# Two GNN and attention layers on one core: adj loads ahead of the packs, relu one step later, two copies between engines swapped

**Profile.** How to read it: one execution, slowest core, us unless ns; L and a number is a source line. 1 busy time by engine, 2 the same in 40 slices (tenths; PEclk the granted TensorE clock), 3 DMA queues, 4 the chain that set the end, 5 groups by cost and what they waited for, 6 DMA issues and landing times.

```text
span 2261.1 us, 42446 instructions
## 1 busy us (share of the span) xinstructions
PE 2137.0 (95%) x14627; PEld 1688.9 (75%) x14627; DVE 1581.3 (70%) x4012; ACT 1571.9 (70%) x3509; POOL 301.7 (13%) x659
## 2 busy tenths in 40 slices
PE   6999998689999999999999999999999999999996
PEld 5778886567777777777777777777777777777774
DVE  5888886366767676767676767676767686767675
ACT  3544443287777777777777777777777787777785
POOL 0000000010202020202020202020202020202011
PEclk9999999799999999999999999999999999999999
DMA  6443433677777777777777777777777777777771
GB/s 229 162 159 138 151 127 113 122 114 128 138 127 132 131 132 129 137 126 137 128 127 129 133 129 137 128 133 129 132 127 132 130 138 126 134 129 128 126 106 46
DMA packets 149008, 297.18 MB, mean 131 GB/s; under 512 B 14514, under 2 KB 14546, under 8 KB 148690
## 3 DMA queue, kind: packets, MB, share of 16 engines
q1 hardware_dynamic: 137490, 256.97, 60.9%
q0 software_dynamic: 11328, 37.76, 5.9%
HBM read 110.12 MB, written 50.33 MB: 71 GB/s over the span
## 4 chain that ended last, share of the span: by engine, by line
PE 62%; issue 13%; DMA 10%; DVE 8%; ACT 4%; SPq 1%; POOL 0%; DVEq 0%; ACTq 0%; POOLq 0%
PE bank L605 24%; PE bank L651 16%; PE bank L635 9%; PE bank L620 7%; DMA adj_sb<-in_adj_dram 5%; DMA v<-outT_spill 4%; DVE prob L1166 4%; PE bank L525 2%; PE bank L542 2%; ACT prob L872 2%; PE bank L577 1%; ACT probT L770 1%; SPq L376 1%; DVE z L1130 1%; DVE st_ln L1123 1%
## 5 line engine op out<-in xcount | busy, mean ns | idle before, releaser
L1166 DVE CUSTOM_DVE_ANT_0 prob<-bank,adj_sb 128x512 f32<-128x512 f32 x1024 | 657.2, 685 | 152.9 <-PE bank L620 121.7
L872 ACT ACTIVATE prob<-prob,neg_max 128x512 f32<-128x512 f32 x1024 | 731.5, 723 | 11.2 <-DVE neg_max L1175 7.5
L770 ACT ACTIVATE probT<-bank 128x512 f32<-128x512 f32 x832 | 459.8, 593 | 292.6 <-PE bank L651 288.8
L651 PE MATMUL bank<-ident,prob 128*128 128x128 f32 x4096 | 544.8, 276 | 16.0 <-ACT probT L770 14.7
L651 PEld LDWEIGHTS bank<-ident,prob 128*128 128x128 f32 x4096 | 465.2, 141 | 126.0 <-issue 51.2
L620 PE MATMUL bank<-kp,qp 128*128 128x512 f32 x1024 | 352.7, 426 | 52.4 <-DVE row_max L1166 42.9
L1180 DVE COPY probT<-bank 128x512 f32<-128x512 f32 x192 | 131.7, 686 | 261.4 <-PE bank L651 261.4
L635 PE MATMUL bank<-probT,v 128*32 128x256 f32 x4096 | 248.8, 383 | 0.1
L620 PEld LDWEIGHTS bank<-kp,qp 128*128 128x128 f32 x1024 | 177.6, 191 | 91.8 <-DVE row_max L1166 63.0
L872 ACT ACTIVATION_READ_ACCUMULATOR prob<-prob,neg_max 128x1 f32 x1024 | 203.9, 199 | 0.0
L605 PE MATMUL bank<-woT,oT 128*128 128x512 f32 x768 | 203.5, 401 | 0.0
(11 more groups left out here) (112 smaller groups left out, 2088.3 us busy)
## 6 DMA issues: line engine op xcount, KB each, us to landing
kp<-stage_k SPq DMA_DIRECT2D x256, 256.0 KB, 6.9
qp<-stage_q SPq DMA_DIRECT2D x256, 256.0 KB, 8.2
x_raw<-in_x_dram SPq DMA_DIRECT2D x16, 1024.0 KB, 7.5
adj_raw<-in_adj_t_dram SPq DMA_DIRECT2D x16, 1024.0 KB, 9.6
outT_spill<-outT SPq DMA_DIRECT2D x16, 1024.0 KB, 5.2
v<-outT_spill SPq DMA_DIRECT2D x16, 1024.0 KB, 15.4
z<-in_x_dram POOLq DMA_DIRECT2D x64, 256.0 KB, 3.5
adj_sb<-in_adj_dram SPq DMA_DIRECT2D x64, 256.0 KB, 7.9
```

The costliest lines, as they stand in the source:

```text
L651: ins = nc.tensor.transpose(t_bank[j % 2][:, mt * P:(mt + 1) * P], prob[:, s % 2, j, mt * P:(mt + 1) * P], ident[:, :])
L770: return nc.scalar.activation(dst, src, ACT.Copy, scale=scale)
L872: nc.scalar.activation(prob[:, s % 2, j, :], prob[:, s % 2, j, :], ACT.Exp, scale=2.0, bias=neg_max[:, s % 2, j:j + 1], accum_out=row_sum[ ...
L1166: nc.vector.tensor_tensor_reduce(prob[:, s % 2, j, :], s_bank[j][:, :], adj_sb[:, t, :], 1.0, LOWEST, ALU.add, ALU.max, row_max[:, g % 2, ...
```

**Timings so far.**

| what | value |
|---|---|
| median of the runs | 2258.58 us |
| profiled execution | 2262.85 us |
| its span | 2261.1 us |
| TensorE busy | 2137.0 us (95%) |
| VectorE busy | 1581.3 us (70%) |
| ScalarE busy | 1571.9 us (70%) |
| mean granted clock | 0.985 |
| DMA, share of q1 (the queue that SyncE issues to) | 60.9% of 16 engines |

**Reference program.**

```python
# layer 0
W = expert_w[argmax(x.mean(axis=1) @ router_w + router_b)]
out = adj @ (x @ W)
y = relu((out - mean_of_expert) * inv * gamma + beta)
x = layernorm(x + y)
# layer 1
a = q @ k.T * scale + (adj + adj)          # per head; q, k, v = x @ Wq.T, ...
p = softmax(a)                             # rows that are all zero give 0
x = layernorm(x + concat_heads(p @ v) @ Wo.T)
```

**Patch.** Three edits. In the two tables of steps, the relus of the next batch come one step later, and ScalarE's copies of the fourth head are made in steps 1, 4, 5 and 6, where they were made in 3, 4, 5 and 6; VectorE makes the other twelve, so it gains the copy of step 3 and gives up that of step 1. In SyncE's loop the load of adj for the next batch is issued ahead of the pack of the same step. The relus then belong to steps 2 (tile 0), 3 (tiles 1 and 2) and 4 (tile 3); y_rows is left in steps 5 to 8.

```diff
-RELU_STEPS = {1: (0,), 2: (1, 2), 3: (3,)}
+RELU_STEPS = {2: (0,), 3: (1, 2), 4: (3,)}
...
-ACT_COPIES_3 = (3, 4, 5, 6)
+ACT_COPIES_3 = (1, 4, 5, 6)
...
                 for s in range(STEPS):
                     kind, i, rel = SLOTS[s]
+                    if s >= 12 and not last:
+                        load_adj(b + 1, s - 12, True)
                     if kind in "kq" and is_live(s, first, last):
                         pack(kind, b + rel, i)
                     if s == 9 and not last:
                         spill_x1(b + 1)
-                    if s >= 12 and not last:
-                        load_adj(b + 1, s - 12, True)
                     if s == 13:
                         load_x1(b, last)
```

**After the run.** Faster: a run takes 1.5% less time than it did.

The changed kernel takes 2224.94 us (median of five, 2223.59 to 2226.46) against 2258.58 before (median of five, 2251.90 to 2259.41): a ratio of 0.9854, 95% interval 0.9843 to 0.9866, so 33.6 us less. The forecast was 2221.5 us, 37.1 less; the measured time lies 3.4 us above it, inside its range of 2213 to 2229. Timed again later beside the kernel before, it took 2224.94 against 2259.17: 0.9847 (0.9833 to 0.9860). Its profiled execution took 2224.26 us, span 2222.5 us.

The account below looks back on a forecast made before the run. TensorE bounds the kernel, except where held behind the loads of adj and v. From the 2258.58 us median, -43.1 (excess of steps 1 to 3) and +6.0 (y_rows) gave 2221.5 us; range 2213 to 2229, 8 in 10 2210 to 2240.

Parts of the forecast that it names:

- The excess of steps 1 to 3: TensorE's time in these steps, batches 1 to 15, above the undisturbed 18.28 us each: 43.1 us, all to be won.
- ScalarE asks for v at T2 + 9.3: ScalarE reaches relu 0 9.3 us after step 2's start (T2), so its wait for v goes in nearly every batch.
- v, too, comes about 0.7 us earlier: With adj 0 in a queue gap ahead of pack q0, all behind it, including v, lands about 0.7 us earlier.
- The adj loads go early: adj 0 issued after pack k0, adj 2 behind load_x1, adj 3 ahead of pack q1; VectorE's wait for adj goes altogether.
- adj 0 fits the hole, so q0 isn't moved: 0: The 0.74 us adj 0 load fits a queue gap ahead of pack q0: cost 0, ends 0 and 11 us.
- The swap of copies costs nothing: ScalarE's step 1 copy and VectorE's at step 4's start are covered: nothing; without that cover up to 9 us.
- y_rows: 0.40 us a batch, 6.0 in all: In step 5 TensorE's transposes of v wait for relu 3: 0.40 us new idle time, 6.0 over 15 batches, ends 0 and 12.
- Nearly all of it comes with the relu and its load: Steps 1 to 3: the 43.1 us excess blamed on the relu and v, as batch 15, without relu, shows only 0.34.
- That is why batch 7 loses 5.5 us and batch 1 only 2.2: Steps 1 to 3: the difference blamed on the lower clock after the pause, mean 0.93 in batch 7, 1.00 in batch 1.
- Rival 1: v is still waited for in step 2, so half of the gain of 43 is left: 2243 us; chance 0.11.
- Rival 2: New stalls are larger (pack q0, VectorE's copy, relu 3): 26 us more, at most 2248, 2234 expected; chance 0.15.
- Rivals 3 and 4: Slower, pack q0 behind adj 0 bounding step 15's start: 2296, chance 0.04; ScalarE's wait for v only moves: 2258.6, chance 0.04.

Follow-up runs that it names:

- Second pair: Both kernels unchanged, profiled once more: one execution of the kernel before at 2259.07 us; the changed kernel 2224.94 us against 2259.17.
- First pair: The first profiled executions of the kernel before and the changed kernel, 2262.85 and 2224.26 us.

**Why the prediction was right, point by point.**

- *The excess of steps 1 to 3 goes whole.* Right: 317.33 to 274.30, -43.0 where -43.1 stood.
- *ScalarE asks for v at T2 + 9.3.* Right: T2 + 9.28. The wait was gone in all but one batch, 0.2 us in total, and the room was thin: with 9.28 us to the relu, v landed up to 9.6 us after the start of step 2 (batch 13). "v, too, comes about 0.7 us earlier" held for the median alone (15.4 to 15.1 us from issue to landing), and the worst came later, 18.1 after 17.1:

```profile
DMA to landing us min/median/max: 5.3/15.1/18.1
```

- *The adj loads go early.* Right. SyncE in the changed kernel, batches 6 and 7: adj 0 goes at 1194.61, right behind pack k0, adj 2 at 1205.19 behind load_x1, adj 3 at 1216.40, right behind pack k1 and ahead of pack q1.

```profile
1194.61 0.59 SPq L361 DMA_DIRECT2D adj_sb<-in_adj_dram  x1
...
1205.19 0.43 SPq L361 DMA_DIRECT2D adj_sb<-in_adj_dram  x1
...
1216.40 0.59 SPq L361 DMA_DIRECT2D adj_sb<-in_adj_dram  x1
...
1221.03 0.39 SPq L365 DMA_DIRECT2D v<-outT_spill  x1
```

- *adj 0 fits the hole, so q0 isn't moved: 0.* Wrong in its reason, and a little in its number. The hole of the earlier trace rows, a DMA share of 0.15, is filled:

```profile
1200.00:1201.00 1.00, 1.00 (x10) 0.90 (x9) 1.00 (x5) 0.92 (x4) 0.00 (x0) 1.00 0.92 164
```

  and q0 is moved all the same. In batch 9 its last part is issued 1.4 us before the start of step 14, and lands this long after, in the changed kernel and with adj 0 behind:

```profile
DMA to landing us min/median/max: 9.1/9.1/9.1
```

```profile
DMA to landing us min/median/max: 8.1/8.1/8.1
```

  Over batches 0 to 14 it lands on average 6.68 us after the start of step 14 in the kernel before, 7.20 in the changed one and 6.73 with adj 0 behind: 0.5 us of the 0.74 that were priced. What kept the cost at 1.1 us was the spare time: TensorE is 7.43 us on its way to step 15, and the step grew only in the six batches where q0 landed after more than 7.4. The spare time is 0.0 to 1.4 us in the kernel before, so the 1.4 that the prediction counted were those of the best batch. That the term came out small is in part luck. The Trainium skill (DMA: Bandwidth & Descriptors, "Queues, rings and completion order") states that each DMA engine takes its descriptors in ring order. The trace agrees: q0's landing went with adj 0's place, and v's moved against it.
- *The swap of copies costs nothing.* Right, by two runs; it even gives 0.5 to 1.1 us in batch 0. VectorE's new copy starts at 1242.84 in batch 7, and bias_and_max at 1243.44 ends 0.68 us ahead of the fourth score matmul at 1244.80:

```profile
1242.84 0.68 DVE L1180 COPY probT<-bank 128x512 f32<-128x512 f32 x1
1243.44 0.68 DVE L1166 CUSTOM_DVE_ANT_0 prob<-bank,adj_sb 128x512 f32<-128x512 f32 x1
```

- *y_rows: 0.40 us a batch, 6.0 in all.* The right mechanism, mis-sized. It measured 0.51, 7.6 in all. The relu ends at 1253.82, as forecast relative to the step; y_rows follows 0.14 us behind, where I had allowed 0.06. The row shows 0.34 us of idle time; step 5 is 0.50 longer (5.91 to 6.41), and the rest is counted as busy.
- *The sum.* The mechanism held and three sizes were off: y_rows by 1.6 us, q0 by 0.9 to 1.4, and the excess, which the forecast took from one profiled execution and subtracted from the median of others. That execution stood 4.3 us above the median; in the second profile the excess is 41.7, 1.4 less. Batch 0, left at nothing, gave 0.9 back. Taken pair by pair the account nearly closes. Second pair: -41.6 (steps 1 to 3) + 7.8 (step 5) + 1.4 (step 14) - 1.0 (batch 0, steps 1 to 3) = -33.4, and the spans went from 2257.3 to 2224.5, -32.8. First pair: -43.0 + 7.6 + 0.9 - 0.9 = -35.4 of the -38.6 in the spans. Of the rest 1.4 lie ahead of the second part, whose first score matmul starts at 441.7 us instead of 443.2, and 1.5 in step 0 of batch 0 (10.6 for 12.1 us). The second pair shows neither: there these are 0.8 later and 0.2 longer. They vary between executions.
- *"Nearly all of it comes with the relu and its load"* (from batch 15's 0.34). Wrong, though no term of the sum hung on it: with the wait for v gone and nothing else changed, 31.1 us of excess stayed, behind adj 3.
- *"That is why batch 7 loses 5.5 us and batch 1 only 2.2"*, put to the clock. By the earlier trace rows it is in part plain idle time: 23.82 - 20.44 = 3.4 us against 20.43 - 18.57 = 1.9. That leaves 1.9 of the 3.4 us between the two to the longer busy time.
- *Rival 1* (v still waited for, half the gain lost) didn't come, but with adj 0 behind q0 it begins: 2.9 us of waits. *Rival 2* came to some 2.7 us over what was priced, far from 26. *Rivals 3 and 4* didn't.

What the prediction didn't say, and the runs showed, is that each edit needs the other: 2.4 and 3.9 us alone, 31 together.

What stays open is why v's last part lands so unevenly. In batch 6 of the kernel before, 15 of the semaphore's 16 increments for v had come by 1137.72 and the last at 1140.94. Which transfer held that one up wasn't tried.

The best version that the runs point to is the changed kernel with the fourth relu in step 3: 2218.01 us, 0.9828 of the kernel before.

**What to carry to other kernels.**

Two waits in the same stretch hide each other: taking one away buys little, so before trying an edit ask what ends last there once it is gone, and what comes behind it. The relus alone won 12 us in the stretch and lost 7.7 at their reader; the adj loads alone won 11.5 in two steps and lost 6.6 in the third, at the lower clock; together they won 43. So try the edits together. Price a wait by the stretch of the bounding engine, compared with a stretch of the same work that runs free, and never by its total in the list of waits. And when work is moved later, look for its reader: the relu that moved one step too far cost 7.6 us of a gain of 43, and moving it back by one slot returned all but 0.8.

**What the runs showed that I had not expected.**

The price of a late load isn't linear. With the adj loads alone ahead, four of the 15 stretches ran at 18.3 us (batch 15, which waits for no load of v, among them) and the longest took 25.87, with a mean granted clock of 0.87 (part of it at 1.2 GHz instead of 2.4) after TensorE had stood idle for 4.69 us; PE's busy time in it was 21.18 us for the work that takes 18.28 with no pause. So a mean landing time says little: the late ones carry the cost. The length of the pause alone doesn't tell whether the clock falls: with the relus alone it fell behind 1.80 us (batch 1) and didn't behind 2.14 (batch 6).
